# Layer norms on VectorE alone, by statistics instructions and a root from exponent bits

**Profiler page.** How to read it: one execution, slowest core, us unless ns; L and a number is a source line. 1 busy time by engine, 2 the same in 40 slices (tenths; PEclk the granted TensorE clock), 3 DMA queues, 4 the chain that set the end, 5 groups by cost and what they waited for, 6 DMA issues and landing times.

```text
span 1556.6 us, 23406 instructions
## 1 busy us (share of the span) xinstructions
PE 1078.0 (69%) x8994; PEld 540.1 (35%) x8995; DVE 1101.7 (71%) x1429; ACT 1103.8 (71%) x542; POOL 1058.3 (68%) x293
## 2 busy tenths in 40 slices
PE   4239943656768777867876986877778775268974
PEld 4126632111223223323322432422332344146653
DVE  6514458677897887987989789789798865325534
ACT  2114423999989989989999999998999961023431
POOL 0443322999899799979989989988998920512342
PEclk9999975999999899999999999989999986579988
DMA  9111152000343136037036135223503754941132
GB/s 314 30 47 51 49 179 84 1 1 1 109 68 96 65 71 137 1 109 145 20 109 109 56 109 84 80 87 65 121 35 89 149 163 121 137 99 33 39 97 87
DMA packets 131748, 134.23 MB, mean 86 GB/s; under 512 B 74553, under 2 KB 110786, under 8 KB 130370
## 3 DMA queue, kind: packets, MB, share of 16 engines
q1 hardware_dynamic: 126786, 122.83, 32.5%
q0 software_dynamic: 4864, 10.00, 2.2%
HBM read 76.36 MB, written 56.44 MB: 85 GB/s over the span
## 4 chain that ended last, share of the span: by engine, by line
POOL 42%; PE 19%; ACT 14%; issue 11%; DVE 10%; DMA 3%; SPq 1%; DVEq 0%; POOLq 0%; ACTq 0%
POOL A L541 40%; ACT A L620 6%; PE CT L1183 5%; ACT A L626 5%; PE ACC L1204 4%; POOL sorted_tokens L515 2%; PE ACC L1197 2%; PE CT L1158 1%; PE ACC L1247 1%; DMA band<-R 1%; DVE A L949 1%; DVE X L920 1%; DVE A L758 1%; SPq L437 1%; DVE RD L1019 1%
## 5 line engine op out<-in xcount | busy, mean ns | idle before, releaser
L541 POOL TENSOR_TENSOR A<-DPAD 128x4092 f32<-128x4092 f32 (+5 forms) x96 | 691.8, 7225 | 74.5 <-PE ACC L1247 74.0
L1247 PE MATMUL ACC<-A,WSEL 128*32 128x512 f32 (+15 forms) x4032 | 502.4, 614 | 191.2 <-ACT A L620 160.2
L949 DVE SCALAR_TENSOR_TENSOR A<-SPAD,PCOL,CT 128x1022 f32<-128x1022 f32 (+15 forms) x504 | 596.9, 1246 | 48.7 <-PE ACC L1247 48.4
L620 ACT ACTIVATE A<-A,BDMG 128x3072 f32<-128x3072 f32 (+15 forms) x128 | 456.0, 3563 | 19.4 <-POOL A L541 18.6
L626 ACT ACTIVATE A<-A 128x3072 f32<-128x3072 f32 (+15 forms) x128 | 444.3, 3471 | 24.5 <-DVE A L949 24.5
L1247 PEld LDWEIGHTS ACC<-A,WSEL 128*32 128x32 f32 x4032 | 114.2, 112 | 465.4 <-issue 214.3
L541 POOL TENSOR_TENSOR A<-DPAD,DNOW 128x3072 f32<-128x3072 f32 (+3 forms) x32 | 218.4, 6824 | 56.6 <-DVE DPAD L933 49.6
L597 ACT ACTIVATE A<-A 128x512 f32<-128x512 f32 x88 | 55.4, 630 | 282.2 <-DVE A L906 282.2
L524 POOL DMA_INDIRECT expert_outputs<-A x88 | 85.0, 966 | 212.1 <-DVE A L913 206.4
L515 POOL DMA_INDIRECT sorted_tokens<-LT,A x64 | 62.2, 971 | 96.8 <-DVE A L872 77.9
L901 DVE TENSOR_SCALAR A<-ACC,COLS 128x128 f32<-128x128 f32 x48 | 16.8, 351 | 85.6 <-PE ACC L1190 81.0
(11 more groups left out here) (187 smaller groups left out, 1280.7 us busy)
## 6 DMA issues: line engine op xcount, KB each, us to landing
R<-band SPq DMA_DIRECT2D x32, 1024.0 KB, 7.8
exponentials<-LT SPq DMA_DIRECT2D x8, 2080.0 KB, 6.4
R<-exponentials SPq DMA_DIRECT2D x8, 2048.0 KB, 12.6
band<-R SPq DMA_DIRECT2D x128, 128.0 KB, 6.3
sorted_tokens<-R SPq DMA_DIRECT2D x2, 3096.0 KB, 13.4
A<-sorted_tokens SPq DMA_DIRECT2D x88, 64.5 KB, 1.9
YT<-in_L_ffn_b_dram SPq DMA_DIRECT2D x2, 2048.0 KB, 13.0
LT<-expert_outputs SPq DMA_DIRECT2D x8, 512.0 KB, 5.6
```

The costliest lines, as they stand in the source:

```text
L541: pool.tensor_tensor(DQ[m % 2][:, 0:n, lo:T], one, other, ALU.subtract).then_inc(diff_d, 1)
L620: act.activation(quad, quad, ACT.Gelu, bias=BDMG[:, :], scale=-1.0 if negated(m) else 1.0).then_inc(gelu_d, 1)
L949: last = dve.scalar_tensor_tensor(BQ[m % 2][:, i, lo:T], SPAD[:, PAD - back:PAD - back + T - lo], PCOL[:, HORIZON - 1 - j:HORIZON - j], SP ...
L1247: last = pe.matmul(sums[32 * q:32 * q + 32, cols], WSEL[:, kind, k, :], src, start=(k == 0), stop=(k == 3), tile_position=(0, 32 * q), ski ...
```

**Timings so far.**

- median of 3 runs: 1553.8 us (1553.68 to 1555.46)
- profiled execution: 1558.36 us, span 1556.6 us
- granted TensorE clock, mean: 0.914 of full speed
- VectorE busy: 1101.7 us (71%)
- ScalarE busy: 1103.8 us (71%)
- GpSimd busy: 1058.3 us (68%)
- TensorE matmuls busy: 1078.0 us (69%)
- chain that ended last: GpSimd 42%, TensorE 19%, ScalarE 14%, issue 11%, VectorE 10%

**Task.**

```
def _layernorm(x, axis=-1, eps=1e-05):
    m = jnp.mean(x, axis=axis, keepdims=True)
    v = jnp.var(x, axis=axis, keepdims=True)
    return (x - m) / jnp.sqrt(v + eps)
...
    x = x + 0.5 * _L0_ffn_ref(_layernorm(x, axis=-1), ...)
    x = x + _L0_attn_ref(_layernorm(x, axis=-1), ...)
    x = x + 0.5 * _L0_ffn_ref(_layernorm(x, axis=-1), ...)
    return x
```

**Change tried.** Per tile, one statistics instruction gives counts, means and sums of squares of the features, and an aggregating instruction gives mean and variance. For the 8 tiles of a batch together, the inverse root starts from the argument's bits (shifted right by one and subtracted from 0x5f3759df) and takes three Newton steps of three instructions each. Per tile, one instruction subtracts the mean and multiplies by the inverse root. ScalarE's squares and roots are gone, and a batch is normed in one piece, where before the centring of the next batch came in between. In norm 2 VectorE norms batch 0 whole, then makes the values of the last attention unit (task 2), then norms batches 1 and 2; the fourth batch is normed whole in slot 13 of the experts.

```diff
...
@@ -112,8 +112,6 @@
         W1F = [R[:, 0:E * FF], A[0][:, :, :].rearrange("p i t -> p (i t)")]
         W2F = [R[:, E * FF:2 * E * FF], A[1][:, :, :].rearrange("p i t -> p (i t)")]
         B2S = [RD, DPAD[1]]
-        NSQ = [[AF[6][:, 0:T], AF[7][:, 0:T]]] * 2 + [[DPAD[0][:, 0:T], DNOW[0][:, 0:T]]]
-        NSQ = [[f.rearrange("p (n d) -> p n d", d=D) for f in pair] for pair in NSQ]
         UT = [[AF[2][:, 0:T], AF[3][:, 0:T]], [DNOW[1][:, 0:T], AF[6][:, T:2 * T]]]
         GTAT = (0, 0, 6 * TILES * E)
         GT = [[AF[5][:, GTAT[g] + i * COUNT[g] * E:GTAT[g] + (i + 1) * COUNT[g] * E].rearrange(
@@ -135,6 +133,9 @@
         CNTI = AF[4][:, 1344:1352].bitcast(i32)
         EIDF = AF[4][:, 1352:1400]
         EID = AF[4][:, 1400:1448].bitcast(i32)
+        PARTS = AF[4][:, 1448:1496].rearrange("p (n k) -> p n k", k=6)
+        MOMENTS = AF[4][:, 1496:1512].rearrange("p (n k) -> p n k", k=2)
+        ARG, ROOT, STEP = (AF[4][:, 1512 + 8 * k:1520 + 8 * k] for k in range(3))
         MARKS = [AF[2][:, 0:SORTED[0] * E], AF[5][:, GTAT[2]:GTAT[2] + (EARLY + E) * E],
                  AF[4][:, 1792:1792 + (TB + E) * E]]
         ONES = AF[4][:, 1536:1536 + P]
...
@@ -555,25 +553,6 @@
         @block.scalar
         def _(act):
-            def squares(r, b):
-                act.wait_ge(norm_centred, B * r + b + 1)
-                act.activation(NSQ[r][b % 2], U[:, b * TB:(b + 1) * TB, :], ACT.Square).then_inc(norm_squares, 1)
-
-            def roots(r, b):
-                act.wait_ge(norm_args, B * r + b + 1)
-                cols = slice(b * TB, (b + 1) * TB)
-                act.activation(STAT[:, 5, cols], STAT[:, 2, cols], ACT.Sqrt).then_inc(norm_roots, 1)
-
-            def norm(r, after):
-
-                for b in range(B + 2):
-                    if b < B:
-                        squares(r, b)
-                    if 1 <= b <= B:
-                        roots(r, b - 1)
-                    if b >= 2:
-                        after(b - 2)
-
             def evacuate(ph, b):
                 act.wait_ge(u_transposed, 2 * B * ph + b + 1)
@@ -600,7 +579,8 @@
                     later(down_done, act, ph, i, c, 2)
                     act.activation(HST[ph][c % 2], ACC[0][:, (c % 2) * BANK:(c % 2 + 1) * BANK], ACT.Copy
                                    ).then_inc(ht_ready, 1)
-            norm(0, lambda b: evacuate(0, b))
+            for b in range(B):
+                evacuate(0, b)
             gate_exponentials(0)
             slots(act, lambda i, c, held: silu(0, i, c, held))
             act.wait_ge(consts_ready, 1)
@@ -609,7 +589,8 @@
                 act.wait_ge(u_transposed, B + b + 1)
                 act.activation(YT[:, b * T:(b + 1) * T], ACC[b % 2][:, :], ACT.Copy).then_inc(yt_ready, 1)
-            norm(1, tokens)
+            for b in range(B):
+                tokens(b)
             act.wait_ge(weights_ready, 6)
             act.activation(G0[:, 0:1], BDMG[:, :], ACT.Gelu).then_inc(g0_ready, 1)
             act.activation(G0[:, 1:2], PCOL[:, HORIZON - 1:HORIZON], ACT.Gelu).then_inc(g0_ready, 1)
@@ -655,18 +636,10 @@
             exponentials(UNITS - 1, 1)
             for b in range(B - 1):
-                squares(2, b)
-                if b > 0:
-                    roots(2, b - 1)
-            roots(2, B - 2)
-            for b in range(B - 1):
                 evacuate(1, b)
             gate_exponentials(1)
             for c in range(-2, SORTED[1] + 1):
                 silu(1, 0, c, None)
-                if c == NORM:
-                    squares(2, B - 1)
-                    roots(2, B - 1)
                 if c == TURN:
                     evacuate(1, B - 1)
                 if c == SHIFT:
@@ -739,56 +712,39 @@
                 dve.wait_ge(pe_const, 5)
                 dve.tensor_copy(F[:, :, :, :].rearrange("p h k c -> p (h k c)"), MX[1][:, :]).then_inc(weights_ready, 1)
-            def wide(row, b):
-                return STAT[:, row, b * TB:(b + 1) * TB].unsqueeze(2).broadcast_to([P, TB, D])
-
-            def norm(r, rms, arrive):
-
-
-                for b in range(B + 1):
-                    if b < B:
-                        arrive(b)
-                        norm_centre(r, b)
-                    if b > 0:
-                        norm_scale(r, b - 1, rms)
-
-            def norm_centre(r, b):
-                tiles = slice(b * TB, (b + 1) * TB)
+            def norm(r, b, rms):
+
                 n = B * r + b + 1
-                dve.tensor_reduce(STAT[:, 0, tiles], X[:, tiles, :], AX.X, ALU.add).then_inc(norm_sums, 1)
-                dve.wait_ge(norm_sums, n)
-                dve.tensor_scalar(STAT[:, 1, tiles], STAT[:, 0, tiles], 1.0 / D, None, ALU.mult
-                                  ).then_inc(norm_means, 1)
-                dve.wait_ge(norm_means, n)
-                dve.tensor_tensor(U[:, tiles, :], X[:, tiles, :], wide(1, b), ALU.subtract
-                                  ).then_inc(norm_centred, 1)
-
-            def norm_scale(r, b, rms):
-                tiles = slice(b * TB, (b + 1) * TB)
-                n = B * r + b + 1
-                dve.wait_ge(norm_squares, n)
-                dve.tensor_reduce(STAT[:, 4, tiles], NSQ[r][b % 2], AX.X, ALU.add).then_inc(norm_vars, 1)
-                dve.wait_ge(norm_vars, n)
-
+                for t in range(TB):
+                    last = dve.bn_stats(PARTS[:, t, :], X[:, b * TB + t, :])
+                last.then_inc(norm_parts, 1)
+                dve.wait_ge(norm_parts, n)
+                for t in range(TB):
+                    last = dve.bn_aggr(MOMENTS[:, t, :], PARTS[:, t, :])
+                last.then_inc(norm_moments, 1)
+                dve.wait_ge(norm_moments, n)
                 slope, base = (1.0 + RMS_EPS, RMS_EPS * LN_EPS) if rms else (1.0, LN_EPS)
-                arg, y, w = STAT[:, 2, tiles], STAT[:, 3, tiles], STAT[:, 0, tiles]
-                dve.tensor_scalar(arg, STAT[:, 4, tiles], slope / D, base, ALU.mult, ALU.add
-                                  ).then_inc(norm_args, 1)
-                dve.wait_ge(norm_roots, n)
-
-                k = 5 * (n - 1)
-                dve.reciprocal(y, STAT[:, 5, tiles]).then_inc(norm_newton, 1)
-                dve.wait_ge(norm_newton, k + 1)
-                dve.tensor_tensor(w, y, y, ALU.mult).then_inc(norm_newton, 1)
-                dve.wait_ge(norm_newton, k + 2)
-                dve.tensor_tensor(w, w, arg, ALU.mult).then_inc(norm_newton, 1)
-                dve.wait_ge(norm_newton, k + 3)
-                dve.tensor_scalar(w, w, -0.5, 1.5, ALU.mult, ALU.add).then_inc(norm_newton, 1)
-                dve.wait_ge(norm_newton, k + 4)
-                dve.tensor_tensor(y, y, w, ALU.mult).then_inc(norm_newton, 1)
-                dve.wait_ge(norm_newton, k + 5)
-                dve.tensor_tensor(U[:, tiles, :], U[:, tiles, :], wide(3, b), ALU.mult).then_inc(norm_ready, 1)
+                dve.tensor_scalar(ARG, MOMENTS[:, :, 1], slope, base, ALU.mult, ALU.add).then_inc(norm_args, 1)
+                dve.wait_ge(norm_args, n)
+                bits = ROOT.bitcast(i32)
+                dve.tensor_scalar(bits, ARG.bitcast(i32), 1, None, ALU.logical_shift_right).then_inc(norm_roots, 1)
+                dve.wait_ge(norm_roots, 2 * n - 1)
+                dve.tensor_scalar(bits, bits, -1.0, float(0x5f3759df), ALU.mult, ALU.add).then_inc(norm_roots, 1)
+                dve.wait_ge(norm_roots, 2 * n)
+
+                k = 9 * (n - 1)
+                for i in range(3):
+                    dve.tensor_tensor(STEP, ROOT, ROOT, ALU.mult).then_inc(norm_newton, 1)
+                    dve.wait_ge(norm_newton, k + 3 * i + 1)
+                    dve.scalar_tensor_tensor(STEP, STEP, -0.5, ARG, ALU.mult, ALU.mult).then_inc(norm_newton, 1)
+                    dve.wait_ge(norm_newton, k + 3 * i + 2)
+                    dve.scalar_tensor_tensor(ROOT, STEP, 1.5, ROOT, ALU.add, ALU.mult).then_inc(norm_newton, 1)
+                    dve.wait_ge(norm_newton, k + 3 * i + 3)
+                for t in range(TB):
+                    last = dve.tensor_scalar(U[:, b * TB + t, :], X[:, b * TB + t, :], MOMENTS[:, t, 0:1],
+                                             ROOT[:, t:t + 1], ALU.subtract, ALU.mult)
+                last.then_inc(norm_ready, 1)
             routed = [0]
@@ -1053,12 +1009,16 @@
                     difference(u, m)
                     task(m - 1, hh, v, vb, u, nxt)
-            norm(0, True, lambda b: dve.wait_ge(x_loaded[b], 16))
+            for b in range(B):
+                dve.wait_ge(x_loaded[b], 16)
+                norm(0, b, True)
             route(0)
             attention_constants()
             dve.wait_ge(ffn_loaded, 16 * (E + 3))
             slots(dve, lambda i, c, held: expert(0, i, c, held))
-            norm(1, False, lambda b: add_outputs(0, b))
+            for b in range(B):
+                add_outputs(0, b)
+                norm(1, b, False)
             for half in range(2):
                 copy_damage(0, 0, half)
```

(19 more changed lines are left out.)

**Outcome.** About level: a run takes 0.48% less time than it did.

The changed kernel takes 1547.0 us in the median of 9 runs (1541.76 to 1548.55), the kernel before 1553.68 us in 9 runs beside them. The ratio is 0.9952, with a 95% interval of 0.9936 to 0.9968: 7.5 us less, between 5.0 and 9.9.

A forecast was written before the change was run, and what follows sets the result against it. The prediction took each norm to stand on the path, so a stage's shift moves the end by about as much. Savings of 3.0, 2.0 and 1.5 us less 1.3 lost gave 5.2 us saved: 1548.6 us, range 1541 to 1559.

The forecast's parts named there:

- the direction: Whole kernel: predicted faster with chance 0.55, same 0.22, slower 0.23.
- Cost of a batch on VectorE: Norming one batch: 7.2 us, from statistics 1.8, aggregations 0.9, twelve dependent steps 2.4 and scalings 2.1, without overlap between batches.
- First norm: Norm feeding the routing: four batches end at 34.7, last gate matmuls start at 37.7 instead of 40.68, 3.0 us saved.
- Second norm: Norm feeding the projections that release GpSimd's long stretch: ends at 256.2 where it ended at 254.9, 1.3 us lost.
- Third norm: Norm feeding the second routing: ScalarE evacuates the first batch at about 1292.3 instead of 1294.27, 2.0 us saved.
- Last batch: Fourth batch, normed among the experts: ScalarE loses its square, root and table loads, about 1.5 us saved.
- The strongest way to slower: Statistics and aggregation cost nearly twice the estimate: batch 8.6 us, first norm +2.6, second loses 6.9, time about 1563 us.

**Why the prediction was right, and where its sizes were off.**

The time lies in the range and near the predicted 1548.6 us, and the direction was right. The main cause of the gain is when ScalarE passes a normed batch on, that is, copies its transposed tiles out of PSUM for TensorE's next matmuls. Before, ScalarE's squares and roots of later batches stood ahead of the copy of the first one, so that TensorE waited. With the arithmetic of before and only those copies moved forward, the kernel took 1548.75 us beside 1555.91, ratio 0.9962: 5.9 us less (3.4 to 8.6), where the change saves 7.5 (5.0 to 9.9). With the new arithmetic and the copies held back, it took 1557.83 us, ratio 1.0012, and nothing of the gain was left. The statistics instructions and the root from bits matter here because they leave ScalarE nothing to put ahead of the copies and, in the first norm, let the first batch be finished earlier, not because they cost VectorE less.

Cost of a batch on VectorE. The prediction built it from neighbouring instructions: 7.2 us. It is 6.83 us: eight statistics instructions take 1.64 us (1.8 estimated), eight aggregations 0.64 (0.9), the twelve steps 2.4 (2.4), the eight scalings 2.14 (2.1). Before, batches followed each other on VectorE in the first norm every 6.48 us (sums starting at 15.98 and 22.46), with seven small steps each and not the eight that the prediction counted, on which nothing hung. So VectorE does a little more than before, and the prediction was right to expect no saving from a cheaper norm.

First norm, predicted 3.0 us saved: 4.23 measured (40.68 to 36.45). For the changed kernel the pace of VectorE was the right bound, and the shorter batch explains the difference: VectorE ended at 33.25 instead of the predicted 34.7. What the prediction left out is why the first norm took longer before. VectorE ended at 32.90 then, even earlier than with the change; but once the first copy was late, transposes, copy and gate matmuls followed one another on TensorE and ScalarE every 6.5 us, and the delay was still there at the last batch. With the old arithmetic and the copies moved forward the last gate matmuls started at 38.80, so 1.88 us were to be had by ScalarE's order alone. The other 2.35 us are worked out from the timelines, and no run takes them apart: with the change the first batch is normed at 12.77 instead of 16.07. Before, the next batch's centring (2.6 us) and a wait for the root (1.3 us) came in between, the root standing behind a table load (1.28 us, 12.26 to 13.54). The new batch itself takes 0.6 us more work, and the later ones follow at 6.83 instead of 6.5 us; that leaves about 2.3 us. The Trainium skill, page "ScalarE: Activation LUTs", section "What ACT_TABLE_LOAD costs", gives 1283 ns for the load; the trace's group shows the same 1283.

Second norm, predicted 1.3 us lost: 0.37 lost (39.13 to 39.50). Here VectorE sets the pace, and the shorter batch is again the difference.

Third norm, predicted 2.0 us saved: 5.0 saved (33.82 to 28.82). This is the term that was mis-sized. The reason given, that ScalarE's copy came only after all squares and roots, was right, and its part was 2.6 us: the copy came 17.2 us after the norm's start instead of 19.8. (The prediction put it at 1292.3 without showing the working; 17.2 us after the old start would be 1291.7.) What was missing is what the idle time did to TensorE. Before, it waited 7.0 us, its granted clock fell from 1.00 to 0.50, and the first 16 gate matmuls took 3.58 us and the next transposes 1.95. With the change they take 1.95 and 1.13, at 1.00: 2.45 us more. With the new arithmetic and the copy held back, TensorE was idle for 5.18 us and the gate matmuls took 3.58 us again; with the old arithmetic and the copy moved forward they took 1.95.

Last batch, predicted 1.5 us saved: not shown. From the batch's last add to its gate matmuls it took 18.00 us before and 17.34 with the change, but 18.59 in the kernel with the other copies held back, which differs from the change in no instruction of this stage. The whole stretch behind the third norm was 2.2 us shorter with the change, in one profile of each, which doesn't show a saving of 1.5 either.

The strongest way to slower, a batch of 8.6 us, failed on the cost of the two new instructions: 0.20 us and 0.07 us from one to the next, below both estimates. Its reasoning was sound, since the second norm's length follows VectorE's cost directly; but its 1563 us lay above the prediction's own range, which ended at 1559.

The three stages together saved 8.9 us in the profiles, where the prediction had 3.7 us for them and 5.2 us with the last batch. The measured saving, 7.5 us with an interval of 5.0 to 9.9, holds 8.9 and, barely, 5.2; the attention stage varies by several us from profile to profile, so the time alone doesn't tell them closer apart. That the time came out so near the forecast is in part luck: the third norm saved 3.0 us more than predicted, and the 1.5 us of the last batch are not shown.

**What to carry to other kernels.**

When a change takes work off an engine, look first at what stood behind that work in the engine's own order: here the copies that fed TensorE. Moving them forward in the old kernel saved 5.9 us, where the whole change saved 7.5. A wait that leaves TensorE idle costs twice where its clock falls meanwhile, once for the wait and once for the work after it. Compare stages by their own start and end, and not the spans of two profiles, when a long stage between them varies by as much as the gain.

**What was not expected of the hardware.**

A statistics instruction on 128x128 fp32 takes 277 ns, but eight independent ones overlap to 1.64 us, 0.20 us from one to the next; an aggregation takes 153 ns, and eight of them 0.64 us. A subtract-and-multiply by two scalars per partition on the same tile is not faster than the multiply-add of two tiles: eight take 2.14 us and 2.19 us.

TensorE's granted clock did not stay up in norm 2 of the changed kernel: it was at 1.00 while the first gate matmuls ran, 0.67 in the next 2 us, with 0.94 us of matmuls in them, and then 0.50, although the engine was busy for 3.64 of the following 3.70 us.
